# Router logits of a MetaFormer layer: column groups by channel half and token half instead of by token quarter

**Profile.** The page is one execution under the profiler, slowest core; times in us unless marked ns, Lnnn a source line. Parts: engine busy times, 40 slices in busy tenths (PEclk is TensorE's granted clock), DMA queues, the critical chain, the costliest instruction groups (busy, mean ns, idle before and its releaser), DMA issues.

```text
span 4165.6 us, 85204 instructions
## 1 busy us (share of the span) xinstructions
PE 4012.1 (96%) x24900; PEld 3209.9 (77%) x24900; DVE 3404.3 (82%) x9230; ACT 3201.2 (77%) x5954; POOL 1572.9 (38%) x1541
## 2 busy tenths in 40 slices
PE   4499999999999999999999999999999999999998
PEld 2377778877778877778877788877778877777877
DVE  6788888888888888888888888888888888888753
ACT  3578878778878777878778878778878777878765
POOL 0333344433334443334443334443334443334441
PEclk8699999999999999999999999999999999999999
DMA  5445444445444445444445444445444445444330
GB/s 166 138 151 172 147 157 149 157 139 174 150 150 149 157 140 173 152 148 150 157 143 171 151 147 152 155 141 173 156 142 152 154 148 167 160 138 135 105 107 31
DMA packets 436235, 614.89 MB, mean 148 GB/s; under 512 B 42688, under 2 KB 314754, under 8 KB 435740
## 3 DMA queue, kind: packets, MB, share of 16 engines
q1 hardware_dynamic: 362012, 473.43, 35.7%
q0 software_dynamic: 73728, 135.56, 9.2%
HBM read 339.15 MB, written 337.64 MB: 162 GB/s over the span
## 4 chain that ended last, share of the span: by engine, by line
PE 86%; ACT 6%; DVE 4%; issue 3%; POOL 1%; SPq 0%; DMA 0%; POOLq 0%; DVEq 0%; ACTq 0%
PE psum L610 31%; PE psum L622 31%; PE psum L475 15%; ACT T L661 4%; PE psum L565 3%; PE psum L515 3%; POOL x_table L442 1%; ACT g L723 1%; PE psum L503 1%; PE psum L526 1%; DVE stats L826 1%; ACT g_hi L729 0%; DVE g_lo L982 0%; DVE above L913 0%; DVE T L851 0%
## 5 line engine op out<-in xcount | busy, mean ns | idle before, releaser
L454 POOL DMA_INDIRECT out<-rows x512 | 532.1, 1039 | 2029.3 <-DVE rows L965 1891.6
L442 POOL DMA_INDIRECT x_table<-T,index x1024 | 1039.6, 1015 | 560.1 <-issue 557.1
L723 ACT ACTIVATE g<-psum,fb 128x512 f32<-128x512 f32 x1024 | 704.3, 688 | 318.0 <-PE psum L610 206.3
L982 DVE TENSOR_TENSOR g_lo<-g,g_hi 128x512 fp32r<-128x512 f32 x1024 | 697.3, 684 | 255.8 <-ACT g_hi L729 206.3
L610 PE MATMUL psum<-xs_hi,w_hi 128*128 128x512 f32 x2048 | 850.9, 415 | 14.7 <-DVE xs_lo L972 5.7
L622 PE MATMUL psum<-g_hi,w_hi 128*128 128x512 f32 x2048 | 849.7, 415 | 1.3 <-ACT un L703 1.3
L610 PE MATMUL psum<-xs_lo,w_hi 128*128 128x512 f32 x2048 | 803.2, 392 | 0.0
L610 PE MATMUL psum<-xs_hi,w_lo 128*128 128x512 f32 x2048 | 801.2, 391 | 0.0
L622 PE MATMUL psum<-g_hi,w_lo 128*128 128x512 f32 x2048 | 801.1, 391 | 0.0
L622 PE MATMUL psum<-g_lo,w_hi 128*128 128x512 f32 x2048 | 799.8, 391 | 0.0
L729 ACT CAST g_hi<-g 128x512 fp32r<-128x512 f32 x1024 | 635.4, 620 | 14.9
(11 more groups left out here) (119 smaller groups left out, 5447.5 us busy)
## 6 DMA issues: line engine op xcount, KB each, us to landing
T<-x_tokens SPq DMA_DIRECT2D x256, 512.0 KB, 6.1
X<-x SPq DMA_DIRECT2D x256, 512.0 KB, 4.6
out<-T SPq DMA_DIRECT2D x256, 512.0 KB, 4.7
rows<-x_table SPq DMA_DIRECT2D x128, 520.0 KB, 3.9
x_table<-T,index POOLq DMA_INDIRECT x1024
out<-rows POOLq DMA_INDIRECT x512, 2.4
T<-ffn_w SPq DMA_DIRECT2D x2, 1024.0 KB, 6.5
cw<-conv_w SPq DMA_DIRECT2D x2, 128.0 KB, 4.2
```

What stands on the lines that cost most here:

```text
L442: pool.indirect_dma_start(x_table[q], IndirectOffsetOnAxis(ap=index[:, j:j + 1], axis=0), T[q][:, j, :], None, bounds_check=CHOSEN - 1, oo ...
L454: pool.indirect_dma_start(out, IndirectOffsetOnAxis(ap=row_id, axis=0), rows[k][:, i, 0:C], None, bounds_check=ROWS - 1, oob_is_err=False) ...
L723: nc.scalar.activation(fresh[:], h_ps[s % 2][:], ACT.Gelu_apprx_tanh, bias=fb1[:, h:h + 1]).then_inc(s_g, 1)
L982: nc.vector.tensor_tensor(g_lo[place(q, s, LO_RING)][:], g[place(q, s, G_RING)][:], g_hi[s % HI_RING][:].bitcast(F32), ALU.subtract).then_ ...
```

**Starting point.**

| what | value |
|---|---|
| time, median of 3 | 4171.35 us (4168.57 to 4171.62) |
| profiled execution | 4167.44 us, span 4165.6 us |
| TensorE products (PE) | 4012.1 us busy, 96% |
| TensorE weight loads (PEld) | 3209.9 us, 77% |
| VectorE (DVE) | 3404.3 us, 82% |
| ScalarE (ACT) | 3201.2 us, 77% |
| GpSimd (POOL) | 1572.9 us, 38% |
| chain that ended last | PE 86%, ACT 6%, DVE 4%, issue 3% |
| of it, line products L565 | 3% |
| granted TensorE clock, mean | 0.985 |

**Computes.**

```python
x = x + conv_branch(_ln_c(x))              # (32, 256, 64, 64)
t = _to_tokens(x)                          # (32, 4096, 256)
u = _ln_t(t)
weights = (jnp.einsum('bsd,do->bso', u, wr) + br)[..., 0]
_, idx = jax.lax.top_k(weights, 2048)
sel_idx = idx[:, :2047]
sel = take(u, sel_idx)
y = (gelu(sel @ w1 + b1) @ w2 + b2) * weights[sel_idx]
t = t + u + scatter(y, sel_idx)
```

**Change tried.** The four column groups are now filled once: groups 0 and 1 take the first half of the channels with the first and second 256 tokens of the chunk, groups 2 and 3 the second half of the channels with the same tokens. Nothing is accumulated in PSUM; the lines are 256 wide, and so is ScalarE's copy. `pick` has two columns, each with a one at the lines of both channel halves, so the product that turns lines into columns also adds the halves. As the lines hold 256 tokens, that product is made twice, for the first and the second 128 columns of the lines; each writes every second of the chunk's four logit columns. A float32 product is executed as two passes, so the line products go from 16 passes of 128 columns to 8 of 256, and the flattening from 2 passes to 4.

```diff
-        pick = sb("pick", [P, 4], F32)
-        lines = sb("lines", [P, P], F32)
+        pick = sb("pick", [P, 2], F32)
+        lines = sb("lines", [P, 2 * P], F32)
...
             def flatten(b, k):
 
                 pe.wait_ge(s_flat, CHUNKS * b + k + 1)
-                col = LOGIT_COL + 4 * k
-                return nc.tensor.matmul(gate_ps[:, col:col + 4], lines[:], pick[:], start=True, stop=True)
+                for i in range(2):
+                    col = LOGIT_COL + 4 * k + i
+                    m = nc.tensor.matmul(gate_ps[:, col:col + 3:2], lines[:, tokens(i, P)], pick[:],
+                                         start=True, stop=True)
+                return m
...
-                    for h in range(HALVES):
-                        for j in range(4):
-                            m = nc.tensor.matmul(gate_ps[32 * j:32 * (j + 1), LINE_COL:LINE_COL + P], rw_c[:, h, :],
-                                                 X[:, h, tokens(4 * (k % X_RING) + j, P)], start=(h == 0),
-                                                 stop=(h == HALVES - 1), tile_position=(0, 32 * j),
-                                                 skip_group_check=True)
+                    for h in range(HALVES):
+                        for n in range(2):
+                            i = 2 * h + n
+                            m = nc.tensor.matmul(gate_ps[32 * i:32 * (i + 1), LINE_COL:LINE_COL + 2 * P], rw_c[:, h, :],
+                                                 X[:, h, tokens(2 * (k % X_RING) + n, 2 * P)], start=True, stop=True,
+                                                 tile_position=(0, 32 * i), skip_group_check=True)
...
-                    nc.scalar.copy(lines[:], gate_ps[:, LINE_COL:LINE_COL + P]).then_inc(s_flat, 1)
+                    nc.scalar.copy(lines[:], gate_ps[:, LINE_COL:LINE_COL + 2 * P]).then_inc(s_flat, 1)
...
-        np.arange(n_tokens).reshape(P, blocks), np.kron(np.eye(4), np.eye(P // 4)[:, 0:1])], axis=1).astype(np.float32)
+        np.arange(n_tokens).reshape(P, blocks), np.kron(np.tile(np.eye(2), (2, 1)), np.eye(P // 4)[:, 0:1])], axis=1).astype(np.float32)
```

More of the change, by code:

```diff
@@ L360, in _ @@
             for dst, width in ((ident[:], P), (tri_f, P), (digits[:].rearrange("p k d -> p (k d)"), 4 * DIGITS),
-                               (group_mask[:], KGROUPS), (spare[:], EXTRA), (out_row[:], BLOCKS), (pick[:], 4)):
+                               (group_mask[:], KGROUPS), (spare[:], EXTRA), (out_row[:], BLOCKS), (pick[:], 2)):
                 sp.dma_start(dst, consts[:, n:n + width]).then_inc(s_const, DMA)
```

**Forecast.** The prediction took TensorE to bound the kernel where the change acts. Flattening at +51 us and fewer switches between passes at -13 us gave +38 us, so 4209 us, with a range of 4165 to 4232 us.

**After the run.** New time over old: 1.0111, so slower.

The changed kernel takes 4216.55 us (median of 4, 4215.43 to 4218.10) against 4171.28 us: the ratio is 1.0111, with a 95% interval of 1.0099 to 1.0123. It is slower by 1.1%, some 45 us.

A forecast was written before the change was run, and what follows sets the result against it.

The forecast's parts named there:

- TensorE bounds this stretch: Around the router's line products, waits go from one TensorE group straight to the next; any addition is paid 256 times.
- The flattening's price: Product turning lines into columns, made twice: two further passes with nothing to hide behind, 0.20 us a chunk, 51 us slower.
- The line products: Router's products in column groups: half the passes at doubled columns leave the columns streamed per column group unchanged.
- the small term: Fewer switches between passes in the router's column-group products: 0.05 us a chunk, 13 us in all, given back.
- The other side: Router's column-group products limited by passes: halving them takes 73 us, giving 4149 us; chance of faster 0.16.
- ScalarE's wider copy: ScalarE's copy of the lines doubles its width, 271 ns to perhaps 0.39 us; no link of this stretch, counted nothing.

**Why the prediction was right.**

The prediction was 4209 us, slower by 0.9%; the kernel takes 4216.55 us, slower by 1.1%. The main cause of the outcome is the second flattening product: each chunk now turns its lines into columns with two products where one did it before, which lengthens TensorE's sequence from 0.12 to 0.34 us in each of 256 chunks. With that second product added to the kernel before, and nothing else, the kernel took 4216.71 us; with it removed from the changed kernel, and all else left, 4169.0 us, the time of the kernel before.

**TensorE bounds this stretch: right.** The forecast counted each microsecond on TensorE's sequence as paid in full. Of 0.22 us x 256 = 56 us on the chain, about 45 us arrived in the median times (41 to 51 us by the interval), and 50.4 us in the spans of the two profiled executions. In those, TensorE's products were busy for 55.3 us more and TensorE stood idle for 4.9 us less (153.5 us before, 148.6 us after), so what did not arrive there was taken out of TensorE's own waits. From image to image the pace slowed by 1.56 us where eight chunks should give 1.76 us. So nearly all is paid, though not all: TensorE has a few waits that shorten when its sequence grows. Which of them gave way was not isolated.

**The flattening's price: right, slightly small.** The forecast took 0.20 us a chunk for the second product, from the spacing of two 128x128 weight loads (0.11 us each), and held that it has no transposes to hide behind as the first has. The chain shows 0.22 us. Four loads take 0.53 us where two take 0.30 us, and the price is the same whether the product streams two columns or four, so the loads, not the streaming, are what fits it. A fixed price of some 0.11 us for each pass would fit as well: a flattening with narrower weights was not tried. The Trainium skill, in the section on LDWEIGHTS of "TensorE: Matmul & The Clock Gate", puts a load at its columns over 1.2 in ns, by estimate 107 ns for 128 columns; the 0.11 us between loads agree, while the record of a single load lasts 0.19 us.

**The line products: right in kind, and the small term was nothing.** The line products are the router's products with 32-column weights in the four column groups. The forecast said that halving the number of passes while doubling their columns leaves the streaming unchanged, and gave back 0.05 us a chunk (13 us) for fewer switches. The entry on the chain is 0.57 us with 16 passes and with 8, so the 13 us did not come: this is the term that was mis-sized. With the 8 passes cut to half the columns the entry fell to 0.36 us and the time by 49 us to 4167.41 us, so this part does go by streamed columns.

**The other side: not borne out.** The strongest way to a faster kernel was a line stage bound by the number of passes, with 73 us to gain. Half the passes at the same columns gained nothing on the chain.

**ScalarE's wider copy: rightly left out.** It takes 106 ns longer a chunk. With the wide copy alone in the kernel before, ScalarE was 24 us busier and the time stayed at 4169.17 us.

Both errors made the forecast too low, by 5 us for the flattening and 13 us for the switches, and the share that was not paid made up for part of them: 56 us on the chain instead of 38, of which 45 us were paid. That the forecast came within 8 us of the measured time is in part luck.

**What to carry to other kernels.**

Merging small products that already run side by side in column groups gained nothing here, as the columns streamed per group stayed the same; count columns, not instructions. A layout that needs one more product with full 128x128 float32 weights adds two more passes with a weight load each, however few columns they stream; here that cost 0.22 us each time, in a stretch where TensorE goes from one group straight to the next. Adding up partial sums inside a product that is made anyway was free here in the run with one such product a chunk (4169.0 us, with half of the logits left out), and lost its worth where it took a second one (4216.55 us).

**What the runs showed of the hardware.**

The six FFN products behind the column-group products are late in every variant: they take 1.58 to 1.61 us, with 16 passes, with 8, and with half the columns, where six behind other FFN products take 1.36 us. By the rows below, only about half of these 0.2 us is particular to the column groups. L578 of the changed kernel is a single small product with full-array weights; in this stretch of the chain it stands once behind six FFN products and once behind the line products (L570):

```profile
2021.24 1.36 PE psum L626 x6
2022.60 0.02 PE psum L578
2022.62 1.47 PE psum L614 x6
...
2026.34 0.57 PE psum L570 x8
2026.90 0.12 PE psum L578
2027.02 1.49 PE psum L614 x6
```

Behind FFN products it takes 0.02 us, behind the line products 0.12 us: some 0.1 us are paid by whatever uses the full array first after the column groups. The six FFN products behind it take 1.47 and 1.49 us, some 0.1 us more than 1.36, in both places: that part comes behind a small full-array product too. The Trainium skill, in the key properties of "TensorEngine Tiling (Array Packing)", says that a change of the tiling mode drains TensorE; the rows agree with a price of that kind, of some 0.1 us, but no run here isolated it.

Cutting the line products to half the columns takes 256 columns off each column group (two passes, each 128 columns shorter) and 0.21 us off the chain: 0.8 ns a column for these float32 passes. The products of the FFN, 512 columns in a single pass, with operands declared as float32r, take 1.36 to 1.39 us for six, 0.45 ns a column.
